# Projection weights ahead of the taps, the D term of every tile on TensorE, and new orders for all engines

**Trace summary.** How to read it: one execution, slowest core, us unless ns; L and a number is a source line. 1 busy time by engine, 2 the same in 40 slices (tenths; PEclk the granted TensorE clock), 3 DMA queues, 4 the chain that set the end, 5 groups by cost and what they waited for, 6 DMA issues and landing times.

```text
span 110.0 us, 1864 instructions; the slowest of 8 cores (106.4 to 110.0 us)
## 1 busy us (share of the span) xinstructions
PE 96.5 (88%) x571; PEld 79.5 (72%) x571; DVE 67.6 (61%) x163; ACT 64.8 (59%) x168; POOL 57.9 (53%) x77
## 2 busy tenths in 40 slices
PE   5999669999799999999749999999999997785480
PEld 5998567999799999897533558775668797673360
DVE  0024310000186999999988169996999689884951
ACT  4011204107659999999999999975157203346840
POOL 6208300000000399999969939746998994116600
PEclk9999965699999999999997559999999999999755
DMA  3989999998303500000992000000000000000011
GB/s 76 297 209 281 203 388 370 299 302 230 133 0 51 215 4 0 0 7 3 182 295 80 0 0 0 0 0 6 0 0 0 0 0 3 0 0 3 0 34 47
DMA packets 3276, 10.23 MB, mean 93 GB/s; under 512 B 417, under 2 KB 1233, under 8 KB 3138
## 3 DMA queue, kind: packets, MB, share of 16 engines
q1 hardware_dynamic: 3248, 10.07, 31.9%
q10 hardware_dynamic: 18, 0.03, 0.1%
HBM read 9.68 MB, written 0.44 MB: 92 GB/s over the span
## 4 chain that ended last, share of the span: by engine, by line
PE 45%; ACT 24%; DVE 12%; DMA 11%; issue 4%; SPq 2%; POOL 1%; DVEq 0%; ACTq 0%
PE ps L1196 14%; ACT dec L660 13%; DMA wi<-w_in 11%; PE ps L1164 9%; PE ps L1086 9%; PE ps L1061 4%; ACT L578 2%; DVE y L973 2%; PE ps L1210 2%; ACT f L678 2%; DVE sm L986 2%; SPq L450 2%; PE ps L1098 1%; PE ps L1247 1%; ACT xc L620 1%
## 5 line engine op out<-in xcount | busy, mean ns | idle before, releaser
L535 POOL TENSOR_TENSOR rings<-rings,Cs 128x408 f32<-128x408 f32 (+2 forms) x30 | 31.9, 1076 | 30.1 <-ACT Cs L634 23.8
L864 DVE TENSOR_TENSOR_SCAN rings<-dec,ps 128x408 f32<-128x408 f32 (+2 forms) x30 | 30.9, 1052 | 2.5 <-PE ps L1196 1.8
L660 ACT ACTIVATE dec<-dlt,A 128x96 f32<-128x96 f32 (+1 forms) x96 | 29.0, 393 | 0.0
L1164 PE MATMUL ps<-rings,ident 128*128 128x255 f32 (+3 forms) x88 | 20.7, 383 | 0.1
L1164 PEld LDWEIGHTS ps<-rings,ident 128*128 128x128 f32 x88 | 15.9, 196 | 4.8 <-issue 2.6
L1196 PE MATMUL ps<-cw 85*128 85x425 f32 (+1 forms) x36 | 17.9, 621 | 1.4 <-ACT cw L645 1.4
L1086 PE MATMUL ps<-xinT,cw 128*128 128x128 f32 (+2 forms) x144 | 18.7, 291 | 0.2 <-ACT xinT L608 0.2
L1086 PEld LDWEIGHTS ps<-xinT,cw 128*128 128x128 f32 x144 | 18.0, 205 | 0.6 <-ACT xinT L608 0.6
L1196 PEld LDWEIGHTS ps<-cw 85*128 85x128 f32 x36 | 7.4, 216 | 6.6 <-issue 4.8
L790 DVE TENSOR_SCALAR xinT<-ps,head 128x136 f32<-128x136 f32 x6 | 1.9, 350 | 16.1 <-PE ps L1098 16.1
L1061 PE MATMUL ps<-xnT,wi 96*128 96x136 f32 x48 | 7.7, 321 | 1.9 <-DMA wi<-w_in 1.9
(11 more groups left out here) (126 smaller groups left out, 124.6 us busy)
## 6 DMA issues: line engine op xcount, KB each, us to landing
cw<-conv_w SPq DMA_DIRECT2D x4, 576.0 KB, 13.0
Cs<-c_rows SPq DMA_DIRECT2D x2, 680.0 KB, 7.1
raw<-f_in SPq DMA_DIRECT2D x1, 1024.0 KB, 17.9
wdx<-w_dtx SPq DMA_DIRECT2D x1, 720.0 KB, 19.0
Cs<-c_rows SPq DMA_DIRECT2D x1, 612.0 KB, 5.1
wi<-w_in SPq DMA_DIRECT2D x1, 576.0 KB, 12.0
row<-rows SPq DMA_DIRECT2D x1, 544.0 KB, 20.6
head<-first SPq DMA_DIRECT2D x1, 525.5 KB, 6.2
```

The costliest lines, as they stand in the source:

```text
L535: product = pool.tensor_tensor(h, h, flat(Cs[t][:, s0:s0 + ns, :]), ALU.mult)
L660: last = act.activation(to, src, ACT.Exp, scale=A[:, c, s:s + 1])
L864: dve.tensor_tensor_scan(ring[k % RING][:, 0:n], flat(dec[g][:, c, TILES_OF[g].index(t), s0:s0 + ns, :]), w, 0.0, ALU.mult, ALU.add).then_ ...
L1164: last = pe.matmul(bank(b, nc_ * M[t], P, cs[0] * M[t]), ident[:], h[:, :, r * M[t]:(r + 1) * M[t]], start=False, stop=(end and r == left ...
```

**Old kernel.**

| | before |
|---|---|
| time, median of 3 | 112.61 us (112.34 to 113.33) |
| time of the profiled execution | 111.83 us |
| its span | 110.0 us |
| TensorE, busy | 96.5 us (88%) |
| VectorE | 67.6 us (61%) |
| ScalarE | 64.8 us (59%) |
| GpSimd | 57.9 us (53%) |
| moved by DMA | 10.23 MB |

**Computes.**

```python
h = concat([cls_tok, patches @ tok_w + conv_b + pos])            # 17 tokens an image, 192 wide
x, z = split(layernorm(h) @ W_in)                                # 384 + 384
xc = silu(conv(x, conv_w) + conv_b)                              # 4 taps, 384 -> 384 channels
B, C = split(xc @ W_x); d = softplus(xc @ W_dt + b_dt)
s_t = exp(d_t * A) * s_(t-1) + (d_t * xc_t) * B_t                # 16 states a channel
y = (sum_states(s_t * C_t) + D * xc) * silu(z)
h = h + layernorm(y @ W_out) * gamma + beta
up, gate = split(bitlinear(layernorm(h), w_in, g_in))            # rms norm, int8 x ternary
h = h + bitlinear(silu(gate) * up, w_out, g_out)
```

**Modification.** The load of the input weights `wi` goes ahead of the first tap, tap 2 ahead of tap 1, and `rows` to the end. The D term of tile 0, an elementwise product on VectorE, becomes three products by a diagonal matrix on TensorE. `eye` is made later in VectorE's list. The lists of TensorE, VectorE, ScalarE and GpSimd are written anew, and "zero" entries are placed in TensorE's.

```diff
-D_BY_PE = {1, 2}
+D_BY_PE = {0, 1, 2}
 DVE_WEIGHED = set()
...
-SP_ORDER = ['in0', 'in1', 'x1', 'tap1', 'wi', 'tap2', 'tap0', 'tap3', 'raw1', 'dtx', 'rows', 'raw2', 'wo']
+SP_ORDER = ['in0', 'in1', 'x1', 'wi', 'tap2', 'tap1', 'tap0', 'tap3', 'raw1', 'dtx', 'raw2', 'wo', 'rows']
 PE_BEFORE = {
-    0: [("warm", 19, 0, 7), ("emb", 0, 0, 4), ("emb", 0, 1, 4), ("emb", 1, 0, 5), ("turnx", 0, 0, 4),
-        ("turnx", 1, 0, 0), ("warm", 0, 0, 1), ("xin", 0, 0, 4), ("turnx", 2, 0, 2), ("conv", 0, 0, 6),
-        ("conv", 0, 1, 6), ("conv", 0, 2, 6), ("conv", 0, 3, 5), ("conv", 0, 4, 5), ("conv", 0, 5, 5),
-        ("conv", 0, 6, 6), ("conv", 0, 7, 5), ("warm", 0, 0, 1), ("w", 0, 0, 5)],
-    1: [("conv", 0, 8, 1), ("conv", 0, 9, 1), ("conv", 0, 10, 1), ("conv", 0, 11, 1), ("dt", 0, 0, 3),
-        ("dt", 0, 1, 4), ("bc", 0, 0, 6), ("xin", 1, 0, 1), ("dt", 0, 2, 0), ("selB", 0, 0, 2), ("conv", 1, 0, 1),
-        ("conv", 1, 1, 1), ("conv", 1, 2, 1), ("selC", 0, 0, 4), ("conv", 1, 3, 1), ("w", 1, 0, 3)],
-    2: [("dterm", 0, 0, 7), ("selB", 0, 1, 0), ("w", 2, 0, 6)],
...
-    8: [("selB", 0, 2, 1), ("sum", 0, 0, 7), ("bT", 1, 0, 2), ("bc", 1, 0, 4), ("dt", 1, 0, 6), ("selB", 0, 3, 5),
-        ("bT", 2, 0, 0), ("w", 8, 0, 3)],
...
-    12: [("turnu", 1, 0, 3), ("turnu", 2, 0, 6), ("wsum", 0, 0, 0), ("w", 12, 0, 5)],
...
-    len(UNITS): [("sum", 8, 0, 7), ("sum", 9, 0, 7), ("sum", 10, 0, 7), ("out", 2, 0, 0), ("turn1", 1, 0, 6),
-        ("up", 1, 0, 4), ("warm", 2, 0, 7), ("gate", 1, 0, 6), ("warm", 7, 0, 7), ("turn1", 2, 0, 1),
-        ("gate", 2, 0, 3), ("warm", 0, 0, 7), ("up", 2, 0, 5), ("turn2", 0, 0, 4), ("ffn2", 0, 0, 3),
-        ("turn2", 1, 0, 6), ("turn2", 2, 0, 4), ("turn2", 2, 1, 0), ("ffn2", 1, 0, 6), ("ffn2", 2, 0, 5)],
+    0: [("warm", 13, 0, 7), ("warm", 18, 0, 1), ("warm", 0, 0, 7), ("emb", 0, 0, 0), ("emb", 0, 1, 0),
+        ("emb", 1, 0, 5), ("turnx", 0, 0, 4), ("turnx", 1, 0, 0), ("xin", 0, 0, 3), ("turnx", 2, 0, 6),
+        ("conv", 0, 0, 3), ("conv", 0, 1, 3), ("warm", 0, 0, 7), ("conv", 0, 2, 3), ("conv", 0, 3, 0),
+        ("conv", 0, 4, 0), ("conv", 0, 5, 0), ("conv", 0, 6, 3), ("w", 0, 0, 2)],
+    1: [("conv", 0, 7, 0), ("conv", 0, 8, 5), ("conv", 0, 9, 5), ("conv", 0, 10, 5), ("conv", 0, 11, 5),
+        ("warm", 0, 0, 1), ("dt", 0, 0, 3), ("bc", 0, 0, 1), ("xin", 1, 0, 5), ("dt", 0, 1, 3), ("warm", 0, 0, 7),
+        ("dt", 0, 2, 6), ("w", 1, 0, 2)],
+    2: [("dterm", 0, 0, 7), ("zero", 0, 0, 7), ("selB", 0, 0, 4), ("selC", 0, 0, 0), ("conv", 1, 0, 1),
+        ("zero", 0, 0, 7), ("conv", 1, 1, 1), ("conv", 1, 2, 1), ("conv", 1, 3, 1), ("w", 2, 0, 6)],
+    3: [("conv", 1, 4, 1), ("conv", 1, 5, 1), ("w", 3, 0, 5)],
+    4: [("zero", 0, 0, 7), ("conv", 1, 6, 1), ("w", 4, 0, 5)],
+    5: [("selB", 0, 1, 2), ("zero", 0, 0, 7), ("conv", 1, 7, 1), ("conv", 1, 8, 1), ("conv", 1, 9, 1),
+        ("conv", 1, 10, 1), ("conv", 1, 11, 1), ("w", 5, 0, 6)],
+    6: [("selB", 0, 2, 3), ("z", 0, 0, 4), ("z", 1, 0, 2), ("w", 6, 0, 5)],
+    7: [("wsum", 0, 0, 6), ("bc", 1, 0, 1), ("dt", 1, 0, 5), ("w", 7, 0, 4)],
+    8: [("selB", 0, 3, 3), ("w", 8, 0, 0)],
+    9: [("bT", 1, 0, 1), ("bT", 2, 0, 4), ("sum", 0, 0, 7), ("w", 9, 0, 0)],
+    10: [("sum", 1, 0, 7), ("sum", 2, 0, 7), ("turnu", 1, 0, 0), ("w", 10, 0, 1)],
+    11: [("turnu", 2, 0, 4), ("w", 11, 0, 1)],
...
+    27: [("zero", 1, 0, 7), ("out", 1, 0, 2), ("w", 27, 0, 6)],
+    28: [("dterm", 2, 0, 7), ("w", 28, 0, 5)],
+    29: [("sum", 7, 0, 7), ("w", 29, 0, 6)],
+    len(UNITS): [("gate", 0, 0, 4), ("up", 0, 0, 3), ("sum", 8, 0, 7), ("sum", 9, 0, 7), ("sum", 10, 0, 7),
+        ("out", 2, 0, 4), ("turn1", 1, 0, 3), ("turn2", 0, 0, 5), ("gate", 1, 0, 0), ("up", 1, 0, 6),
+        ("warm", 8, 0, 7), ("turn1", 2, 0, 2), ("gate", 2, 0, 3), ("up", 2, 0, 2), ("warm", 12, 0, 7),
+        ("ffn2", 0, 0, 5), ("turn2", 1, 0, 4), ("turn2", 2, 0, 2), ("turn2", 2, 1, 3), ("ffn2", 1, 0, 4),
+        ("ffn2", 2, 0, 0), ("warm", 8, 0, 7)],
...
 DVE_BEFORE = {
     0: [("first_moments", 0), ("normalise", 0), ("first_moments", 1), ("normalise", 1), ("first_moments", 2),
-        ("normalise", 2), ("clamp_delta", 0, 0), ("clamp_delta", 0, 1), ("make_delta", 0, 0), ("split_bc", 0),
-        ("make_delta", 0, 1), ("clamp_delta", 0, 2), ("make_delta", 0, 2)],
-    4: [("d_term", 0)],
+        ("normalise", 2), ("clamp_delta", 0, 0), ("make_delta", 0, 0), ("make_eye", 0), ("split_bc", 0),
+        ("clamp_delta", 0, 1), ("clamp_delta", 0, 2), ("make_delta", 0, 1), ("make_delta", 0, 2)],
     8: [("split_bc", 1)],
     9: [("clamp_delta", 1, 0)],
-    10: [("make_delta", 1, 0)],
-    13: [("weight_scales", 0)],
-    14: [("scan_out", 0)],
-    18: [("out_moments", 0)],
-    19: [("out_normal", 0)],
-    24: [("first_scales", 0)],
-    25: [("scan_out", 1)],
-    28: [("out_moments", 1)],
-    29: [("ffn_gate", 0)],
-    len(UNITS): [("out_normal", 1), ("first_scales", 1), ("weigh", 0), ("scan_out", 2), ("ffn_amax", 0),
+    10: [("make_delta", 1, 0), ("weight_scales", 0)],
...
 ACT_BEFORE = {
-    0: [("keep_embedding", 0), ("normal_T", 0), ("normal_T", 1), ("keep_embedding", 1), ("x_inner", 0),
-        ("conv_silu", 0, 0), ("normal_T", 2), ("conv_silu", 0, 1), ("weight_sums", 0), ("conv_silu", 0, 2),
-        ("softplus", 0, 0), ("softplus", 0, 1), ("x_inner", 1)],
-    1: [("softplus", 0, 2)],
-    3: [("keep_c", 0, 0)],
-    8: [("conv_silu", 1, 0), ("z_silu", 0), ("weight_sums", 1), ("z_silu", 1)],
-    11: [("keep_b", 1), ("keep_b", 2), ("softplus", 1, 0)],
-    12: [("weight_sums", 2)],
     13: [("keep_uT", 1)],
     14: [("keep_uT", 2)],
-    19: [("weight_round", 0)],
...
+    0: [("keep_embedding", 0), ("normal_T", 0), ("keep_embedding", 1), ("normal_T", 1), ("x_inner", 0),
+        ("conv_silu", 0, 0), ("conv_silu", 0, 1), ("weight_sums", 0), ("normal_T", 2), ("conv_silu", 0, 2),
+        ("softplus", 0, 0), ("weight_sums", 1)],
+    1: [("x_inner", 1), ("softplus", 0, 1), ("softplus", 0, 2), ("keep_c", 0, 0)],
+    3: [("weight_sums", 2)],
+    8: [("conv_silu", 1, 0), ("z_silu", 0), ("z_silu", 1)],
...
 POOL_BEFORE = {
-    0: [("root_x", 0), ("spread_d", 0), ("root_x", 1), ("root_x", 2)],
...
+    0: [("spread_d", 0), ("root_x", 0), ("root_x", 1), ("root_x", 2)],
+    7: [("add_beta", 0)],
     9: [("widen_b", 1)],
-    13: [("add_beta", 0)],
-    14: [("widen_b", 2)],
-    18: [("root_a", 0)],
-    19: [("root_f", 0)],
-    25: [("add_beta", 1), ("root_a", 1)],
-    len(UNITS): [("root_f", 1), ("add_beta", 2), ("root_2", 0), ("root_a", 2), ("root_f", 2), ("weigh", 1),
-        ("root_2", 1), ("weigh", 2), ("root_2", 2)],
+    13: [("widen_b", 2)],
+    15: [("steepen", 0), ("root_a", 0)],
+    18: [("root_f", 0)],
+    21: [("add_beta", 1)],
+    25: [("root_a", 1)],
+    29: [("root_f", 1)],
...
-            dve.wait_ge(S["in1_loaded"], 16)
-            dve.tensor_copy(eye[:], vec[0:HC, V_EYE:V_EYE + 2 * STATE]).then_inc(S["eye_made"], 1)
...
+            def make_eye(_):
+
+                dve.wait_ge(S["in1_loaded"], 16)
+                dve.tensor_copy(eye[:], vec[0:HC, V_EYE:V_EYE + 2 * STATE]).then_inc(S["eye_made"], 1)
```

More of the change, by code:

```diff
@@ L121, in left_after_pairs @@
     return ns - ns // 2 if (t, i) in PAIRED else ns
-SP_ORDER = ['in0', 'in1', 'x1', 'tap1', 'wi', 'tap2', 'tap0', 'tap3', 'raw1', 'dtx', 'rows', 'raw2', 'wo']
+SP_ORDER = ['in0', 'in1', 'x1', 'wi', 'tap2', 'tap1', 'tap0', 'tap3', 'raw1', 'dtx', 'raw2', 'wo', 'rows']
 PE_BEFORE = {
-    0: [("warm", 19, 0, 7), ("emb", 0, 0, 4), ("emb", 0, 1, 4), ("emb", 1, 0, 5), ("turnx", 0, 0, 4),
-        ("turnx", 1, 0, 0), ("warm", 0, 0, 1), ("xin", 0, 0, 4), ("turnx", 2, 0, 2), ("conv", 0, 0, 6),
-        ("conv", 0, 1, 6), ("conv", 0, 2, 6), ("conv", 0, 3, 5), ("conv", 0, 4, 5), ("conv", 0, 5, 5),
-        ("conv", 0, 6, 6), ("conv", 0, 7, 5), ("warm", 0, 0, 1), ("w", 0, 0, 5)],
-    1: [("conv", 0, 8, 1), ("conv", 0, 9, 1), ("conv", 0, 10, 1), ("conv", 0, 11, 1), ("dt", 0, 0, 3),
-        ("dt", 0, 1, 4), ("bc", 0, 0, 6), ("xin", 1, 0, 1), ("dt", 0, 2, 0), ("selB", 0, 0, 2), ("conv", 1, 0, 1),
-        ("conv", 1, 1, 1), ("conv", 1, 2, 1), ("selC", 0, 0, 4), ("conv", 1, 3, 1), ("w", 1, 0, 3)],
-    2: [("dterm", 0, 0, 7), ("selB", 0, 1, 0), ("w", 2, 0, 6)],
[L139 to L142, removed]
[4 rows of a table removed]
-    9: [("sum", 1, 0, 7), ("sum", 2, 0, 7), ("w", 9, 0, 4)],
-    10: [("w", 10, 0, 1)],
-    11: [("w", 11, 0, 2)],
-    12: [("turnu", 1, 0, 3), ("turnu", 2, 0, 6), ("wsum", 0, 0, 0), ("w", 12, 0, 5)],
[15 rows of a table removed]
-    28: [("out", 1, 0, 2), ("dterm", 2, 0, 7), ("w", 28, 0, 0)],
-    29: [("gate", 0, 0, 3), ("sum", 7, 0, 7), ("up", 0, 0, 3), ("w", 29, 0, 0)],
-    len(UNITS): [("sum", 8, 0, 7), ("sum", 9, 0, 7), ("sum", 10, 0, 7), ("out", 2, 0, 0), ("turn1", 1, 0, 6),
-        ("up", 1, 0, 4), ("warm", 2, 0, 7), ("gate", 1, 0, 6), ("warm", 7, 0, 7), ("turn1", 2, 0, 1),
-        ("gate", 2, 0, 3), ("warm", 0, 0, 7), ("up", 2, 0, 5), ("turn2", 0, 0, 4), ("ffn2", 0, 0, 3),
```

(55 more changed lines are left out.)

**After the run.** The edit saved 4.9% of the run time.

The changed kernel takes 106.93 us (median of 4, 106.82 to 107.04) against 112.56 us (112.34 to 113.33) for the kernel before on the same chip: a ratio of 0.951, 95% interval 0.949 to 0.953. In some executions the cores of one die are slower, whatever the kernel: all times here are medians of every execution, while the ratios leave those executions out.

A forecast was written before the change was run, and what follows sets the result against it. The prediction took TensorE to bind until the convolution ends, ScalarE from 33 us and TensorE from 57 us. Terms of -1.1, -0.8 and -0.6 us made 112.6 - 2.5 = 110.1 us, range 107.6 to 113.0.

The forecast's parts named there:

- The chain of what binds: Weights, input product and taps on TensorE until the convolution ends; from 33 us ScalarE's decays; from 57 us TensorE again.
- Moving the weights ahead isn't the saving: At the start, loading wi ahead of tap1 lands it about 1.9 us sooner, but this was not counted as the saving.
- Start to the end of the convolution: Start of the kernel: later input product, but faster products at full clock, net -1.1 us.
- The delay by twelve more products: Ahead of the embedding, 12 more products are 24 instructions, 3.8 us in all, pushing embedding and turns back.
- The convolution was put at 7.9 us: 72 convolution products at full clock take 7.9 us where they took 9.77, which gives 1.9 back.
- warming up to the input product buys the clock: At the start, with almost no gap on TensorE, full clock was expected for input product and convolution.
- ScalarE, forecast -0.8 us: At the first decays, the second input product's copy, behind a 1.03 us wait, moves after them; a weight sum fills in.
- The tail, forecast -0.6 us by clock: At the kernel's end, warming products should lift the last slices' clock, -0.6 us.
- The clock dip after 57 us I leave unchanged: Behind the middle, where TensorE binds again, the fall of the clock was expected to stay, with no saving counted.

**Why the prediction missed.**

The main cause of the 5.6 us is TensorE's clock behind the middle of the kernel. Before the change TensorE stood idle for 0.59 and 1.43 us just ahead of the second tile's first product, and behind that its granted clock fell from 2.4 to 1.2 GHz for up to 7 us on four of the eight cores traced; the stretch from that product to the last scan output took 35.6 us on the slowest core against 32.4 on a core that did not fall. After the change the wait is 0.96 us, no core falls, and the stretch takes 32.2 us, 3.4 us less on the slowest core.

Two runs show that the wait is the cause. With six idle products put into the two waits of the old kernel and nothing else changed, the fall was gone on all eight cores, and the time went from 111.67 to 109.72 us. With 1 us of wait put back into the new kernel (2.00 us in one piece), four cores of five fell (77 of 96), and the time went to 112.76 us: all of the gain lost.

The fall alone is worth 2.0 us to the old kernel, not 3.4. Some of its cores never fell there and were late for another reason, a convolution that ended at up to 29.6 us after the fall of the clock at its start; one of these ended 2.0 us ahead of the slowest. By the traces the rest of the 3.4 us came in only because the new kernel's convolution ends by 28.1 us on every core. Told from that late core that did not fall (span 108.0 us), the other 2.9 us of the 4.9 between the two spans (110.0 and 105.1 us) are some 1.4 at the start, 1.0 between the convolution and the second tile, and 0.6 in the tail.

Step by step:

- The chain of what binds (weights, input product and convolution; then ScalarE; then TensorE) was read rightly, and so was it that the "zero" entries of TensorE's list have a count of 0. They make no products, and nothing of the gain is theirs.
- "Moving the weights ahead isn't the saving": right. With the first tap loaded first again the changed kernel took 106.73 us.
- Start to the end of the convolution, forecast -1.1 us: measured -0.14 on the slowest core, -0.3 between the medians of the cores (28.0 to 27.8 us), and -1.4 between the latest cores of the two kernels (29.6 to 28.1 us). The delay by twelve more products was put at 3.8 us, from the mean of the first 38 instructions (6.05 us), and measured 2.5: the 24 added ones took 0.1 us each. The input product began at 16.2 to 17.4 us, near the 17.1 forecast, since it then waited 0.78 us for the copy of the turn, where 0.4 was allowed. The convolution was put at 7.9 us; it took 8.34 on the six cores at full clock, and 9.6 on the two others, one of which is the slowest. A core that kept its clock, but began later, ended at 28.04 us, only 0.1 us ahead of that one. And the reason given, that warming up to the input product buys the clock, was wrong: with 19 products instead of 31 the changed kernel kept full clock on five of eight cores and took 105.47 us, 1.3 us less. Before, waits of 1.0 to 1.9 us for the weights stood ahead of the input product, and all eight cores fell; with 19 products and the weights loaded first, a wait of 0.38 us stood in the embedding and one of 0.78 us ahead of the input product. That the earlier weights are what keeps the clock in that case is argued from the timeline; 19 products with the tap first were not tried.
- ScalarE, forecast -0.8 us: measured -1.03 from the end of the convolution to the second tile. But the reason was too small. The new order of ScalarE's start alone, put into the old kernel, moved nothing (29.2 us for that stretch instead of 28.85), since ScalarE then waited 1.03 us for VectorE. The gain needs the orders of the other engines. With the D term on VectorE again the second tile started 0.5 us later after the convolution, and the kernel took 107.23 us, a ratio of 0.954 to the kernel before where the whole change has 0.951; more than that 0.5 us the D term cannot claim.
- The tail, forecast -0.6 us by clock: measured -0.63. The last twelve products take 1.4 us instead of 2.3, and the longer waits ahead of them give 0.2 back. The clock is kept where it fell before: a wait of 2.02 us stood there, all eight cores fell within some 1.2 us of its end, and twelve products of ones now fill it. That these products are the reason is read from the traces of before and after; no run changed them alone.
- "The clock dip after 57 us I leave unchanged" is the step that failed: a term put at nothing measured 3.4 us on the slowest core, and with it alone taken away the old kernel gained 2.0. The same prediction explained a fall by an idle TensorE at the start of the kernel, and the trace of before showed that the second fall, too, came right behind a wait (1.43 us, for ScalarE's copy), and the other cores' traces that four of the eight were spared. A fall that comes and goes between cores with the same waits is one that a small change of the wait can remove.

Which of the new orders closed the wait is told only in part. It was not the D term (the wait stayed at 0.84 us without it), nor the part of ScalarE's order that was tried alone (two waits of 0.6 and 0.9 us, four cores fell). By the timelines it is the orders together: the second tile's first unit is ready 1.0 us earlier after the convolution, while TensorE runs three state sums (16 instructions) right ahead of it where it ran two (12), so that it no longer waits for u before it transposes it. That is argued and not shown by a run. One candidate was not tried by itself. In the old kernel ScalarE made the third weight sum (0.83 and 0.19 us from 53.78 us on) shortly before the copy at 56.52 us for which TensorE waited 1.43 us, with only 2.0 us of decays between them. The new order has this sum far ahead, before the fourth of the thirty units.

The Trainium skill's page "TensorE: Matmul & The Clock Gate" says, in "What's actually happening", that the gate knows only two rates and that its timing runs free of the kernel's start, so that the switch comes at another place from run to run. The runs here agree: the falls shown are between a granted clock of 1.00 and 0.50, and with identical waits of 2.00 us 77 of 96 cores fell and 19 did not.

**What to carry to other kernels.**

In each of the late falls here, TensorE had stood idle shortly before: look at every low stretch of the granted clock for the idle time just ahead of it, on several cores, and ask whether the change makes that wait longer or shorter. On one core a fall comes whole or not at all, and on eight cores the slowest one decides, so that 1 us of added wait was worth 5.8 us here. To cost a fall for the kernel, look also at the slowest core that does not fall: it caps what the cure can bring, 2.0 us of 3.4 in the old kernel. Fill a wait only where it is: six products in the right place brought 2 us, twelve in the wrong one cost 1.3.

**What the runs showed of the hardware.**

Late in the kernel, with a wait of 0.8 to 1.0 us in one piece behind a busy stretch, no core fell in any of the five kernels with such a wait (eight cores each, one execution). With 0.59 and 0.87 us, divided by 1.2 us of work, and with 0.59 and 1.43, four of eight fell; with 2.00 us, 77 of 96; with 2.02 us in the tail of the kernel before, eight of eight. A short wait is no safe one everywhere: at the start of the changed kernel, with waits of 0.78 us ahead of the input product and some 0.2 to 0.4 us behind it, the clock fell on two of eight cores, and with 19 products ahead on three of eight. Once fallen behind the middle, the clock stayed at 0.50 for some 7 or 10 us although TensorE was busy all the time.

The price of a fall is not fixed. The same stretch took 35.6 us or 37.3, nothing between, against 32.2 to 32.4 without one, so that it cost 3.3 or 5.1 us.
